# Sync's order of transfers and the packing of the small inputs in a cross-attention and expert kernel

**Profiler page.** The page is one execution under the profiler, slowest core; times in us unless marked ns, Lnnn a source line. Parts: engine busy times, 40 slices in busy tenths (PEclk is TensorE's granted clock), DMA queues, the critical chain, the costliest instruction groups (busy, mean ns, idle before and its releaser), DMA issues.

```text
span 665.7 us, 14162 instructions
## 1 busy us (share of the span) xinstructions
PE 542.6 (82%) x3618; PEld 392.7 (59%) x3618; DVE 475.4 (71%) x1326; ACT 343.3 (52%) x898; POOL 274.4 (41%) x299
## 2 busy tenths in 40 slices
PE   3158899999999999999998996408999999999600
PEld 2024556666566665666565663207899998998500
DVE  5056567787687787777885545896888788888577
ACT  1111366566467664666564676715666666666300
POOL 6533222465446553464423333431444444444400
PEclk9666699999799998999998998558999999999855
DMA  4135444354445544453443105263544444442097
GB/s 142 48 116 138 113 107 124 112 145 129 117 131 133 127 127 122 107 138 111 122 133 101 37 33 236 80 165 90 135 123 121 129 116 114 118 123 82 9 365 261
DMA packets 70261, 82.81 MB, mean 124 GB/s; under 512 B 19411, under 2 KB 61786, under 8 KB 70067
## 3 DMA queue, kind: packets, MB, share of 16 engines
q1 hardware_dynamic: 60067, 61.85, 33.1%
q0 software_dynamic: 7104, 17.39, 8.8%
q10 hardware_dynamic: 3024, 2.76, 1.3%
HBM read 47.67 MB, written 36.26 MB: 126 GB/s over the span
## 4 chain that ended last, share of the span: by engine, by line
PE 34%; DMA 33%; SPq 23%; DVE 4%; issue 4%; ACT 1%; POOL 1%; DVEq 0%; POOLq 0%; ACTq 0%
DMA stage<-hl 24%; PE t_ps L861 11%; SPq L327 8%; SPq L339 8%; PE m_ps L883 7%; DMA mstage<-nmt 4%; PE s_ps L850 4%; PE o_ps L873 3%; PE o_ps L696 2%; PE t_ps L684 2%; DMA out<-yo 2%; PE m_ps L752 1%; SPq L348 1%; DVE yh L1229 1%; SPq L313 1%
## 5 line engine op out<-in xcount | busy, mean ns | idle before, releaser
L934 DVE TENSOR_REDUCE nm<-s_ps 128x2 f32<-128x512 f32 x256 | 171.0, 681 | 74.5 <-PE s_ps L673 72.8
L511 ACT ACTIVATE pt<-t_ps 128x512 f32<-128x512 f32 x256 | 139.3, 599 | 66.7 <-PE t_ps L684 65.3
L673 PE MATMUL s_ps<-kbd,qs 96*128 96x512 f32 x256 | 109.2, 504 | 21.9 <-DMA kbd<-stage 16.1
L479 POOL DMA_INDIRECT ys<-ysb,meta x80 | 78.8, 985 | 111.2 <-DVE ysb L1206 109.0
L684 PE MATMUL t_ps<-qs,kbd 104*128 104x256 f32 x512 | 91.6, 298 | 12.1 <-ACT pt L511 7.0
L684 PEld LDWEIGHTS t_ps<-qs,kbd 104*128 104x128 f32 x512 | 78.6, 193 | 30.4 <-ACT pt L511 13.6
L696 PE MATMUL o_ps<-pt,vt 128*32 128x256 f32 x1024 | 83.9, 400 | 0.0
L861 PE MATMUL t_ps<-w_hi,xtt 128*128 x320 | 79.2, 329 | 0.0
L673 PEld LDWEIGHTS s_ps<-kbd,qs 96*128 96x128 f32 x256 | 47.6, 205 | 46.7 <-DMA kbd<-stage 18.1
L458 POOL DMA_INDIRECT xs<-rows,slotu x64 | 65.0, 1016 | 21.6 <-issue 17.5
L430 POOL TENSOR_SCALAR rstd<-mv 128x1 f32<-128x1 f32 x32 | 8.0, 250 | 149.7 <-DVE mv L977 94.4
(11 more groups left out here) (133 smaller groups left out, 1002.1 us busy)
## 6 DMA issues: line engine op xcount, KB each, us to landing
stage<-hl SPq DMA_DIRECT2D x96, 128.0 KB
xt<-xs SPq DMA_DIRECT2D x80, 128.0 KB
yg<-ys SPq DMA_DIRECT2D x16, 512.0 KB, 5.4
qs<-stage SPq DMA_DIRECT2D x16, 384.0 KB
kbd<-stage SPq DMA_DIRECT2D x64, 96.0 KB
w_lo<-w SPq DMA_DIRECT2D x16, 352.0 KB, 8.9
w_lo<-w SPq DMA_DIRECT2D x1, 4096.0 KB, 13.2
x_all<-x SPq DMA_DIRECT2D x16, 128.0 KB, 2.2
```

Of the source, the lines that this page charges most:

```text
L479: pool.indirect_dma_start(ys, bass.IndirectOffsetOnAxis(ap=meta[:, i % LT, 1:2].bitcast(U32), axis=0), ysb[:, i % TS, :], None, bounds_che ...
L511: act.activation(pt[:, pair % 2, 2 * hh:2 * hh + 2, :].rearrange("p j n -> p (j n)"), t_ps[hh][:, :], ACT.Exp, scale=SCALE).then_inc(exp_d ...
L673: mm = pe.matmul(s_ps[hh][:, :], qs[0:QK, b % QSLOTS, g, c * P:(c + 1) * P], kbd[0:QK, b % QSLOTS, g, 2 * hh:2 * hh + 2, :].rearrange("p j ...
L934: dve.tensor_reduce(nm[:, b % 2, at:at + HG * NC + 1:HG * NC], s_ps[hh][:, :].rearrange("p (j n) -> p j n", j=2), AX.X, ALU.max, negate=Tr ...
```

**Old kernel.**

- median of three runs: 661.67 us
- profiled execution, its own time: 667.7 us
- its span: 665.7 us
- TensorE matmul busy, whole span: 542.6 us (82%)
- VectorE / ScalarE / GpSimd busy: 475.4 / 343.3 / 274.4 us
- TensorE busy, 0 to 60 us: 3.80 + 3.95 + 5.63 + 12.00 us
- TensorE busy, 150 to 400 us: 239.64 of 250 us, granted clock 0.97
- chain that ended last: TensorE 34%, DMA 33%, Sync's issues 23%

**Task.**

```python
# x, ctx: [16 blocks, 128, 256]
q = rotary(Wq @ layernorm(x) + bq); k = rotary(Wk @ ctx + bk); v = Wv @ ctx + bv   # 16 heads of 8
prob = softmax(q.T @ k / sqrt(8))                       # 256 x 256 for each head
x = x + Wm @ (prob @ v) + bm
y = layernorm(x)                                        # 2048 tokens of 256
scores = sigmoid(y @ gate_w.T) + gate_b
w, idx = top_k(scores, 4); w = w / w.sum()
shared = silu(y @ w1s) * (y @ w3s) @ w2s                # hidden 176
routed = sum_k w_k * (silu((y @ w1[e_k]) * (y @ w3[e_k])) @ w2[e_k])   # 16 experts
out = x + shared + routed
```

**Modification.** Three parts. The order of Sync in a step was: read back the split of t+1, maxima of t-1, token and context block t+4, stage writes of t+2, expert weights. It becomes: token block t+4, maxima of t-1, read back the split of t+1, stage writes of t+2, context block t+4, expert weights. The twelve small inputs are laid side by side on the host into three arrays: `wa` (constants, biases, gate bias), `wqk` (query and key weights) and `wb` (the rest). Sync's queue loads the first context block and `wqk`, ScalarE's queue the first token block, `wa` and `wb`. TensorE no longer waits for `wb` before step 0. The eight transfers that write rows of ones into `kbd` move behind the first stage writes, and two of the four fills of `kbd` move to VectorE's step -2.

```diff
-            load(0)
-            for dst, src in SMALL:
-                sp.dma_start(dst[:], src).then_inc(w_loaded, 16)
-            load(1)
-            load(2)
-
-            sp.wait_ge(fill_done, 3)
-            sp.wait_ge(zero_done, 2)
+            sp.dma_start(ctx_sb[:, 0, :], ctx[0]).then_inc(ctx_loaded[0], 16)
+            sp.dma_start(wqk_sb[:].rearrange("p i c n -> p (i c n)"), wqk).then_inc(w_loaded, 16)
+            for b in (1, 2):
+                load_x(b)
+                load_ctx(b)
...
             for t in STEPS:
+                if t + 4 >= 3 and live(t + 4):
+                    load_x(t + 4)
+                if live(t - 1):
+                    load_max(t - 1)
                 if live(t + 1):
                     load_split(t + 1)
-                if live(t - 1):
-                    load_max(t - 1)
-                if t + 4 >= 3 and live(t + 4):
-                    load(t + 4)
                 if live(t + 2):
                     stage_split(t + 2)
+                if t + 4 >= 3 and live(t + 4):
+                    load_ctx(t + 4)
+                if t == -2:
+                    sp.wait_ge(fill_done, 2)
+                    sp.wait_ge(zero_done, 3)
+                    for q in range(0, QSLOTS, 2):
+                        for j in range(HJ):
+                            key_ones(q, j)
                 if live(t):
                     sp.dma_start(w13_lo[:, :, t, :].bitcast(F32), w13[:, :, t, :]).then_inc(w13_loaded, 16)
...
         @block.scalar
         def _(act):
+            act.dma_start(x_all[:, 0, :], x[0]).then_inc(x_loaded[0], 16)
+            act.dma_start(wa_sb[:], wa).then_inc(w_loaded, 16)
+            act.dma_start(wb_sb[:], wb).then_inc(wb_loaded, 16)
...
             pe.wait_ge(w_loaded, W_ALL)
-            pe.wait_ge(setup_done, 3)
             for t in STEPS:
+                if t == 0:
+                    pe.wait_ge(wb_loaded, 16)
+                    pe.wait_ge(setup_done, 3)
...
+            def sign_sin():
+                dve.wait_ge(wb_loaded, 16)
+                dve.tensor_scalar(enc_sb[:, 1, :], enc_sb[:, 1, :], cst_sb[:, C_SIGN:C_SIGN + 1], None, ALU.mult).then_inc(sign_done, 1)
...
+                    if p == 3 and t == -3:
+                        sign_sin()
+                    if p == 3 and t == -2:
+                        zero_keys(2)
+                        zero_keys(3)
```

More of the change, by code:

```diff
@@ L55 @@
 C_P, C_TOK, C_PAD, C_SIGN, C_POW, C_W = 304, 305, 309, 310, 311, 312
+A_CST, A_BQK, A_BM, A_GB = 0, C_W, C_W + 4, C_W + 5
+A_W = A_GB + E
+SG = E + 2 * HID
+B_ENC, B_SG, B_2S = 0, 2 * N, 2 * N + 2 * SG
+B_V = B_2S + 2 * N
+B_BV, B_M, B_W = B_V + P, B_V + 2 * P, B_V + 3 * P
 def constants():
@@ L72, in constants, with build @@
     return c
-def build(nc, x, ctx, wq2, wk2, bqk, wv, bv, enc, wm, bm, gate_b, wsg, w2s, w13, w2, cst, out):
+def build(nc, x, ctx, wa, wqk, wb, w13, w2, out):
     with ExitStack() as stack:
@@ L95, in build @@
         w13_lo = sb("w13_lo", [P, 2, E, 2 * HID], F32R)
-        cst_sb = sb("cst_sb", [P, C_W])
+        wa_sb = sb("wa_sb", [P, A_W])
+        cst_sb = wa_sb[:, A_CST:A_CST + C_W]
+        bqk_sb = wa_sb[:, A_BQK:A_BQK + 4]
+        bm_sb = wa_sb[:, A_BM:A_BM + 1]
+        gb_sb = wa_sb[:, A_GB:A_GB + E]
         u_bf = sb("u_bf", [P, P], BF16)
@@ L101, in build @@
         padi = sb("padi", [P, E], I32)
-        bqk_sb = sb("bqk_sb", [P, 4])
-        bm_sb = sb("bm_sb", [P, 1])
-        gb_sb = sb("gb_sb", [P, E])
         st6 = sb("st6", [P, 2, 6])
@@ L131, in build @@
         ctx_sb = sb("ctx_sb", [P, CSLOTS, N])
-        wq_sb = sb("wq_sb", [P, 2, P])
-        wk_sb = sb("wk_sb", [P, 2, P])
+        wqk_sb = sb("wqk_sb", [P, 2, 2, P])
+        wq_sb, wk_sb = wqk_sb[:, 0], wqk_sb[:, 1]
         route_at = here()
         xo = sb("xo", [P, HG, N])
[L137 to L142, removed]
+        wb_sb = sb("wb_sb", [P, B_W])
+        enc_sb = wb_sb[:, B_ENC:B_ENC + 2 * N].rearrange("p (c n) -> p c n", c=2)
+        wsg_sb = wb_sb[:, B_SG:B_SG + 2 * SG].rearrange("p (c n) -> p c n", c=2)
+        w2s_sb = wb_sb[0:HH, B_2S:B_2S + 2 * N].rearrange("p (c n) -> p c n", c=2)
+        wv_sb = wb_sb[:, B_V:B_V + P]
+        bv_sb = wb_sb[:, B_BV:B_BV + P]
+        wm_sb = wb_sb[:, B_M:B_M + P]
         nm = sb("nm", [P, 2, HJ * HG * NC])
@@ L191, in build @@
         w_loaded = sem("w_loaded")
+        wb_loaded = sem("wb_loaded")
         w13_loaded = sem("w13_loaded")
@@ L275, in build @@
         out_stored = [sem(f"out_stored{i}") for i in range(OSLOTS)]
-        SMALL = [(wq_sb, wq2), (wk_sb, wk2), (bqk_sb, bqk), (wv_sb, wv), (bv_sb, bv), (enc_sb, enc),
-                 (wm_sb, wm), (bm_sb, bm), (gb_sb, gate_b), (wsg_sb, wsg), (w2s_sb, w2s), (cst_sb, cst)]
-        W_ALL = 16 * len(SMALL)
+        W_ALL = 32
         ROUTE = 10
@@ L311, in _, with load_x, load_ctx @@
         def _(sp):
-            def load(b):
+            def load_x(b):
                 sp.dma_start(x_all[:, b, :], x[b]).then_inc(x_loaded[b % CSLOTS], 16)
+            def load_ctx(b):
                 if b >= CSLOTS:
@@ L351, in load_max, with key_ones @@
                              mstage[s].rearrange("j t a n -> (j t) (a n)")).then_inc(m_loaded[q], 16)
-            load(0)
-            for dst, src in SMALL:
-                sp.dma_start(dst[:], src).then_inc(w_loaded, 16)
-            load(1)
-            load(2)
-            sp.wait_ge(fill_done, 3)
-            sp.wait_ge(zero_done, 2)
-            ones = vt[0:2].rearrange("p s c h r -> p (s c h r)").rearrange("p (a n) -> p a n", n=N)
[L362 to L366, removed]
+            sp.dma_start(ctx_sb[:, 0, :], ctx[0]).then_inc(ctx_loaded[0], 16)
[3 more added lines that the diff above has]
+                load_ctx(b)
+            ones = vt[0:2].rearrange("p s c h r -> p (s c h r)").rearrange("p (a n) -> p a n", n=N)
+            def key_ones(q, j):
+                r = QK + 2 * j
+                sp.dma_start(kbd[r:r + 2, q:q + 2, :, j, :].rearrange("p q g n -> p (q g) n").bitcast(F32), ones)\
+                    .then_inc(keyones, 16)
             for t in STEPS:
+                if t + 4 >= 3 and live(t + 4):
+                    load_x(t + 4)
+                if live(t - 1):
+                    load_max(t - 1)
                 if live(t + 1):
                     load_split(t + 1)
-                if live(t - 1):
-                    load_max(t - 1)
-                if t + 4 >= 3 and live(t + 4):
-                    load(t + 4)
                 if live(t + 2):
                     stage_split(t + 2)
+                if t + 4 >= 3 and live(t + 4):
[6 more added lines that the diff above has]
+                            key_ones(q, j)
                 if live(t):
@@ L420, in _ @@
         def _(pool):
-            for q in (0, 1):
-                pool.memset(kbd[:, q].rearrange("p g j n -> p (g j n)").bitcast(F32), 0.0).then_inc(fill_done, 1)
+            pool.memset(kbd[:, 0].rearrange("p g j n -> p (g j n)").bitcast(F32), 0.0).then_inc(fill_done, 1)
             pool.memset(vt[:], 1.0).then_inc(fill_done, 1)
@@ L904, in _, with zero_keys @@
         def _(dve):
-            for q in (2, 3):
+            def zero_keys(q):
                 dve.memset(kbd[:, q].rearrange("p g j n -> p (g j n)").bitcast(F32), 0.0).then_inc(zero_done, 1)
+            zero_keys(1)
             dve.wait_ge(w_loaded, W_ALL)
@@ L910, in _ @@
             dve.memset(msum[:], 0.0).then_inc(setup_done, 1)
-            dve.tensor_scalar(enc_sb[:, 1, :], enc_sb[:, 1, :], cst_sb[:, C_SIGN:C_SIGN + 1], None, ALU.mult).then_inc(sign_done, 1)
+            def sign_sin():
+                dve.wait_ge(wb_loaded, 16)
+                dve.tensor_scalar(enc_sb[:, 1, :], enc_sb[:, 1, :], cst_sb[:, C_SIGN:C_SIGN + 1], None, ALU.mult).then_inc(sign_done, 1)
             def norm1(b, part):
@@ L943, in take_v @@
                 if b == 0:
-                    dve.wait_ge(fill_done, 3)
+                    dve.wait_ge(fill_done, 2)
                     dve.wait_ge(keyones, 16 * HJ * QSLOTS // 2)
@@ L1268, in layout, with beside @@
         w2[at:at + TAIL, 1] = a[f + "w2_routed"][:, P:].transpose(1, 0, 2)
+    w2s = np.zeros((P, 2, N), np.float32)
+    w2s[:HH] = chunks(a[f + "w2_shared"], 2)
+    def beside(*parts):
+        return np.concatenate([np.asarray(p, np.float32).reshape(P, -1) for p in parts], axis=1)
     return {
         "x": a["x"], "ctx": a["ctx_2048"],
[L1271 to L1280, removed]
+        "wa": beside(constants(), heads(bq), heads(twin(bq)), heads(bk), heads(twin(bk)), a[n + "bm"],
+                     np.broadcast_to(a[f + "gate_b"], (P, E))),
+        "wqk": beside(heads(wq).T, heads(twin(wq)).T, heads(wk).T, heads(twin(wk)).T),
+        "wb": beside(enc.transpose(1, 0, 2), chunks(wsg, 2), w2s, by_g(a[n + "Wv"]).T,
+                     np.broadcast_to(by_g(a[n + "bv"][:, None])[:, 0], (P, P)), by_g(a[n + "Wm"].T)),
         "w13": chunks(w13, 2), "w2": w2,
-        "cst": constants(),
     }
```

**Outcome.** The edit saved 2.6% of the run time.

The changed kernel takes 643.62 us (641.07 to 644.66, four runs) against 660.87 us before (656.74 to 662.45, four runs): a ratio of 0.9737, 95% interval 0.9704 to 0.977, so about 17 us less. The profiled execution of after took 644.66 us, close to its median; that of before took 667.7 us, some 7 us above its median, so differences read between the two traces (about 23 us) are larger than the measured gain. Each ratio stands as it was estimated from the runs, and can differ by some tenths of a per cent from the quotient of the two medians.

A forecast was written before the change was run, and what follows sets the result against it. The prediction took the input wait, the Sync-paced first blocks and the long middle, where TensorE can gain only idle time, as bounds. It summed 5 + 2.7 + 6 = 13.7 us off 661.67: 648 us, 8 in 10 between 640 and 657.

The forecast's parts named there:

- The terms of the sum: Savings forecast for three stretches: 5 us at the start, 2.7 us in the first blocks, 6 us in the middle.
- Gate at 5.5 us: 5 us saved: Start: only packed constants and query/key weights gate the first computation, near 5.5 us instead of 10.54 us, saving 5 us.
- the eight transfers of rows of ones into `kbd` fall into the wait for the stage writes: First blocks: the eight key-row transfers fit into the wait for the stage writes, given as 7.65 us.
- 2.5 to 3 us in the first blocks: First token blocks, paced by Sync: token and context issues, about 0.5 us each, leave the chain for three blocks.
- TensorE can gain only its idle time: Middle: waits of 7.0 us for exponentials and 3.6 us for maxima bound the gain; 6 of 10.6 us counted.
- The loop as the pace: Middle: the chain of waits runs through Sync's stage writes (10.77 us), key loads and maxima round trip (1.91 us).
- about 3.5 us shorter than TensorE's: Middle: with maxima ahead of the key loads, Sync's loop gets about 3.5 us shorter than TensorE's.
- The way to the other side: Middle: maxima round trip grows to about 11 us, key loads miss by 2.5 us fourteen times: 683 us; slower chance 0.05.

**Why the prediction was right, and which of its steps were not.**

The forecast was 648 us, between 640 and 657; the kernel took 643.62 us. The main cause is the one named for the middle: Sync's closed loop of transfers (stage writes until they land, key loads, the round trip of the maxima, the next stage writes) paced the attention steps more slowly than TensorE could go, and the new order takes the round trip of the maxima out of that loop. In the traces, between 150 and 215 us, a step took 21.4 to 22.4 us before and 20.6 us after. With the maxima taken ahead of the key loads and nothing else changed, the time was 646.33 us against 659.59 us beside it (ratio 0.9775, 0.9704 to 0.9845); with everything else of the change but Sync's order it was 657.47 us (ratio 0.9961).

The terms of the sum were less good than the sum. The start and the first blocks were to bring 7.7 us and brought 2.2 between the traces (the first transpose of maxima at 56.6 instead of 58.8 us); the middle was to bring 6 us and brought about 14 by the medians. That 13.7 us were forecast and about 17 came is in part luck, since two errors went opposite ways.

*"Gate at 5.5 us: 5 us saved" was wrong in its effect.* The gate did open early: VectorE's first use of the constants moved from 10.56 to 5.16 us (the constants had been the fourteenth transfer on the queue; the prediction counts thirteen). But the third pack, which the rotary step needs, still landed only at about 10.2 us, where the last input had landed at 10.54 us. The Trainium skill, page "DMA: Bandwidth & Descriptors", section "Issuing engines are not separate DMA queues", says that transfers started by different engines run on the same sixteen DMA engines, so starting them from two saves only the issue time. The trace fits it: with two queues the last input landed only about 0.35 us earlier. Every later event lost some of the lead: stage writes 3.8 us earlier (18.03 against 21.87), first key loads 0.9 us (31.66 against 32.58), first scores 0.4 us (37.85 against 38.28). The sentence that failed is the one that had the eight transfers of rows of ones into `kbd` fall into the wait for the stage writes: they took 8.80 us to issue there, against 5.54 us in the idle start of the old kernel, and reached past the landing. Put one step later, they let the first scores start at 34.27 us, and the kernel still took 643.2 us, because they then held the next key loads.

*"2.5 to 3 us in the first blocks" was a little high.* From the first scores to the first transpose of maxima the trace shows 18.8 us after (37.85 to 56.6) and 20.5 us before (38.28 to 58.8): 1.7 us.

*"TensorE can gain only its idle time", 6 of 10.6 us, was the step that failed most.* The fifteen steps behind the first transpose of maxima fell from 318.4 to 297.2 us between the traces, 21.2 us (the profiled execution of before was a long one; by the runs the order is worth 14 to 15 us, 657.47 to 643.62 us). TensorE's idle time in those steps fell only from 17.5 to 8.9 us. The other 12.6 us were time in which it counted as busy, 300.89 against 288.30 us for the same matmuls. Most of that was half clock: after ScalarE had waited 2.43 us for stage writes, TensorE was busy for 0.84 of 2 us and its granted clock then stood at 0.50 (1.2 of 2.4 GHz) from 172 to 178 us. Such falls, three of them from 85 us on, cost 8.5 us in the trace of before and none after (ahead of 85 us both lost about as much, 8.6 and 8.5 us).

The clock is not the whole of it, though. With everything but Sync's order changed, the trace lost only 1.7 us to the clock from 85 us on, and its fifteen steps still took 310.2 us: 7.5 us more idle than after, and 5.5 us more busy. Nearly all of the latter, 4.9 us, is in the transposed scores, the matmuls that wait for ScalarE's exponentials (79.6 against 74.7 us for 456 matmuls; 80.4 in the trace of before). Four of them took 0.99 us right behind such a wait (at 170.51 us of before), and 0.64 us elsewhere (at 167.04 us, for one). What stretches them was not tested.

*The loop as the pace.* Four variants line up (packing alone, expert weights out of the loop, loads moved alone, maxima first alone): the fifteen steps took 310.2, 306.7, 302.3 and 298.0 us as ScalarE waited 17.4, 10.0, 3.3 and 1.5 us for stage writes from 85 us on. The trace of before does not fit into the row (318.4 and 16.9 us); it is that of a long execution, with more time at half clock. Moving the token and context loads alone, 0.9 us of issue, gave 650.86 us; with the expert weights out of the loop and the order untouched, the landing of the stage writes fell by 1 to 2 us and the kernel took 654.77 us. It was not tested apart whether what costs is ScalarE's wait or the late maxima: with ScalarE's operation moved to a later place its wait was gone, but the kernel became slower, 671.97 us; there VectorE's one-hot took 758 ns instead of 489 beside an instruction of GpSimd, and TensorE waited 9.7 us for VectorE's reductions.

The prediction has Sync's loop "about 3.5 us shorter than TensorE's". The rows give 3.5 us off the loop itself (2.6 us for the round trip of the maxima with its issues, 0.9 us for two loads), which leaves it 1.7 to 2.7 us under TensorE's 20.6 us. The sum doesn't rest on it.

*The way to the other side* did show, harmlessly. From the first write of the maxima to the end of the wait the round trip took 2.60 us before (150.45 to 153.05) and 5.6 us after (153.51 to 159.09), between 2.6 and 6.5 us over the middle, and not 11. The key loads were issued by 163.1 us, about 6 us before the next block's scores at 169.08 us.

**What to carry to other kernels.**

When a queue's program waits only for its own transfers, it is a closed loop with a period of its own: add up landing times and issues, and compare with the compute step. Take round trips that can overlap out of that loop first; a loop one or two microseconds too long (here 21.4 to 22.4 against 20.6 us) shows as small stalls on ScalarE and TensorE. Don't take TensorE's idle time as the bound of the gain: read the granted clock beside the busy share, and compare how long the same matmuls take in steps with and without the stall. A lead at the start is worth only what is left of it at the next gate: follow it from event to event, and count the issue time of every transfer that you move into a gap.

**What the runs showed of the hardware that was not expected.**

- In the kernel before, stalls of TensorE of 1.16, 1.41 and 1.64 us were followed by three to seven microseconds at half clock; stalls of 0.91 to 1.06 us in the same run were not. With ScalarE's operation moved, one of 0.97 us (ending at 175.07 us) stood ahead of a fall at about 177.1 us. What decides is open.
- Eight transfers of 16 KB took 5.54 us of Sync to issue on an idle queue, 8.80 us right behind six stage writes, 7.88 us one step later.
- The stage writes landed in 7.65 us in the first steps and 10.8 to 11.1 us later; without the expert weights beside them in 9.07 to 10.22 us. The rest of the difference was not found.
- VectorE's 64-element one-hot took 212 ns on average where GpSimd's split of `hl` ran at another time (old kernel with the maxima ahead of the key loads), 489 ns in the kernel before and 758 ns with ScalarE's operation moved to a later place; one took 1.15 us beside it. In two such overlaps the one-hot ended 0.08 us after GpSimd's instruction (170.91 after 170.83 us, 173.64 after 173.56 us), though it had begun at different points of it. The Trainium skill, page "GPSIMD Engine Reference", section "Key points", says that GpSimd shares its SBUF interfaces with VectorE and that VectorE instructions with two SBUF inputs contend with it; the one-hot has two, and the trace agrees.
